# Dot products of a tile dealt into the lookups in two portions of sixteen quads, not four of eight

## What was changed

Within a group of four units, products are issued after unit `u` up to the number `quads[u + 1]`. Before, eight quads came after the second unit of a group and eight after the fourth. Now all sixteen come after the fourth. The number of matmuls, their operands and the order of all other work stay. The last macro, whose lookups come without products between them, is not touched, nor is the tail.

```diff
-            FIRST_QUADS = (0, 0, 8, 8, 16)
-            THEN_QUADS = (16, 16, 24, 24, 32)
+            FIRST_QUADS = (0, 0, 0, 0, 16)
+            THEN_QUADS = (16, 16, 16, 16, 32)
```

## The computation

```python
e = jnp.stack([tbl_0[ids[:, 0]], ..., tbl_26[ids[:, 26]]], axis=1)   # 2048 x 27 x 128
dot = jnp.einsum('bnd,bmd->bnm', e, e)
z = dot.reshape(2048, 27 * 27)[:, pairs_i_below_j]                  # 351 pairs
h = jnp.concatenate([z, dense_ctx], axis=1)
h = jnp.maximum(h @ W_top1 + b_top1, 0.0)                            # 367 -> 512
h = jnp.maximum(h @ W_top2 + b_top2, 0.0)                            # 512 -> 256
y = h @ W_top3                                                       # 256 -> 1
```

## Baseline

| | before |
|---|---|
| time, median of 3 | 383.27 us (382.91 to 385.34) |
| profiled execution, time / span | 382.3 us / 380.5 us |
| TensorE matmuls busy | 346.1 us (91%), 6222 instructions |
| VectorE busy | 259.2 us (68%) |
| GpSimd busy | 252.6 us (66%) |
| ScalarE busy | 159.3 us (42%) |
| share of TensorE in the chain that ended last | 82% |
| pair products (line 319) in that chain | 13% |
| from 60 to 340 us, TensorE waiting for one-hot matrices | 5.0 us, 6 times, longest 1.2 |
| granted TensorE clock, mean | 0.991 |

### Profiler output for the unedited kernel

How to read it: one execution, slowest core, us unless ns; L and a number is a source line. 1 busy time by engine, 2 the same in 40 slices (tenths; PEclk the granted TensorE clock), 3 DMA queues, 4 the chain that set the end, 5 groups by cost and what they waited for, 6 DMA issues and landing times.

```text
span 380.5 us, 13757 instructions
## 1 busy us (share of the span) xinstructions
PE 346.1 (91%) x6222; PEld 315.3 (83%) x6222; DVE 259.2 (68%) x334; ACT 159.3 (42%) x302; POOL 252.6 (66%) x266
## 2 busy tenths in 40 slices
PE   0585699999999999999999999999999999999996
PEld 0574598998899898998899898997999898997785
DVE  3794688889638991879729892779828993673231
ACT  3655644362345333362354425353353525331311
POOL 3888877777777777777777774777657775772000
PEclk9999699999999999999999999999999999999999
DMA  8999844334233442344223431343314331120000
GB/s 184 256 246 231 220 106 102 111 80 113 64 82 87 108 99 51 94 103 107 74 63 103 106 93 43 81 107 94 88 39 112 103 93 54 54 58 23 3 3 2
DMA packets 18494, 36.52 MB, mean 96 GB/s; under 512 B 5676, under 2 KB 7477, under 8 KB 18436
## 3 DMA queue, kind: packets, MB, share of 16 engines
q1 hardware_dynamic: 9844, 18.59, 19.6%
q0 software_dynamic: 8192, 16.79, 17.8%
q10 hardware_dynamic: 400, 0.26, 0.3%
HBM read 35.61 MB, written 0.01 MB: 94 GB/s over the span
## 4 chain that ended last, share of the span: by engine, by line
PE 82%; DVE 7%; DMA 7%; ACT 2%; issue 2%; SPq 1%; ACTq 0%
PE look L302 22%; PE look L304 19%; PE prod L319 13%; PE mlp L332 11%; PE look L282 7%; PE mlp L338 7%; DMA byj<-in_tbl 5%; DVE hot L600 3%; DMA emb<-in_tbl 2%; PE mlp L327 2%; DVE feats L646 1%; DVE table_lo L587 1%; ACT table_hi L463 1%; PE look L332 1%; PE look L338 1%
## 5 line engine op out<-in xcount | busy, mean ns | idle before, releaser
L260 POOL DMA_INDIRECT rows<-in_tbl,index x256 | 251.6, 983 | 92.0 <-issue 76.0
L600 DVE TENSOR_SCALAR hot<-shifted 125x1056 fp32r<-125x1056 f32 (+3 forms) x200 | 207.3, 1074 | 76.6 <-PE look L304 70.3
L302 PE MATMUL look<-hot,table_hi 125*128 125x256 f32 x720 | 182.4, 293 | 22.8 <-DVE table_lo L587 17.2
L304 PE MATMUL look<-hot,table_lo 125*128 125x256 f32 x720 | 174.1, 282 | 0.0
L302 PEld LDWEIGHTS look<-hot,table_hi 125*128 125x128 f32 x720 | 137.6, 191 | 28.7 <-issue 12.9
L304 PEld LDWEIGHTS look<-hot,table_lo 125*128 125x128 f32 x720 | 137.8, 191 | 0.2
L484 ACT ACTIVATE shifted<-id_rows,shifts 125x512 f32<-125x512 int32 (+1 forms) x96 | 61.0, 685 | 69.1 <-DVE hot L600 67.2
L493 ACT COPY emb<-look 128x256 f32<-128x256 f32 (+1 forms) x96 | 35.3, 457 | 67.2 <-PE look L304 48.8
L319 PEld LDWEIGHTS prod<-emb 128*26 128x26 f32 x4096 | 43.4, 103 | 12.8 <-issue 1.7
L319 PE MATMUL prod<-emb 128*26 128x26 f32 x4096 | 53.2, 191 | 0.8 <-issue 0.3
L332 PE MATMUL mlp<-feats_t,w_sb 128*128 128x256 f32 (+3 forms) x192 | 42.8, 373 | 1.4 <-DVE feats_t L608 0.7
(11 more groups left out here) (44 smaller groups left out, 69.2 us busy)
## 6 DMA issues: line engine op xcount, KB each, us to landing
id_rows<-in_ids_t SPq DMA_DIRECT2D x40, 256.0 KB
rows<-in_tbl,index POOLq DMA_INDIRECT x256
emb<-in_tbl SPq DMA_DIRECT2D x8, 448.0 KB
id_rows<-in_ids_t SPq DMA_DIRECT2D x8, 128.0 KB
byj<-in_tbl SPq DMA_DIRECT2D x2, 448.0 KB
byj<-in_tbl SPq DMA_DIRECT2D x1, 560.0 KB
w_sb<-in_w SPq DMA_DIRECT2D x2, 256.0 KB
w_sb<-in_w SPq DMA_DIRECT2D x1, 512.0 KB
```

The costliest lines, as they stand in the source:

```text
L260: nc.gpsimd.indirect_dma_start(out=rows[r][:, i * DIM:(i + 1) * DIM], out_offset=None, in_=tables[f], in_offset=bass.IndirectOffsetOnAxis( ...
L302: nc.tensor.matmul(half, table_hi[k + i][0:ROWS_P, c, :], seen, start=(c == 0 and i == 0), stop=False, skip_group_check=True)
L304: last = nc.tensor.matmul(half, table_lo[k + i][0:ROWS_P, c, :], seen, start=False, stop=(c == CHUNKS[k] - 1), skip_group_check=True)
L600: nc.vector.tensor_scalar(hot[x % HOTS][0:ROWS_P, 0:pieces * PIECE].rearrange("p (a b) -> p a b", b=PIECE), shifted[use % 2][0:ROWS_P, 0:p ...
```

## On the chip

Change in run time: +2.4%.

The changed kernel took 393.85 us, the median of 4 runs (389.78 to 394.44), against 383.57 us for the kernel before beside it (4 runs, 382.91 to 385.34). The ratio is 1.0235, with a 95% interval from 1.0188 to 1.0281: slower by 10.3 us.

The account below looks back on a forecast made before the run. TensorE was taken to bound the kernel, its matmuls busy for 91% of the span. Gain 5.6 us from breaks less 2.1 us in group 0 gave 3.5 us, so 379.8 us, range 375.5 to 385.5 us.

Parts of the forecast that it names:

- The products themselves stay: In all 28 changed groups: only a break inside each goes, the product matmuls remain as they were; nothing in the sum.
- strongest way to the other side: Portions twice as long run dry twice: 0.22 us more for each of 28, 6.2 us, about 386 us; slower chance 0.15.
- The gain: At 28 removed breaks: the first lookup matmul after products holds the chain 0.32 us, not 0.12; 0.20 each, 5.6 us.
- The second loss: Group 0 of six macros: TensorE waits for VectorE's one-hot matrices, 0.35 us short of the gain each, 2.1 us in all.
- the other groups: Outside group 0: VectorE has had the transposes or layers to fill its ring, so no new wait was expected.

## Looking back

### Why the prediction was wrong

The forecast was 379.8 us with a range of 375.5 to 385.5; the kernel took 393.85, against 383.57 before.

Some words for what follows. A portion is the product matmuls that stand together between two other pieces of TensorE's work: eight quads, 64 matmul records, before, and sixteen quads, 128 records, after. A hole is a time over 30 ns within a portion, or right behind it, in which TensorE starts nothing. The changed stretch runs from the first lookup of the second macro to the last macro's group 4; it holds all 28 changed places, took 286.4 us before and grew by 9.9.

**The main cause of the loss is the holes inside the long portions.** TensorE runs some 45 to 60 records at about 8 ns a step in most of them, then stands idle for 0.2 to 0.3 us, again some 25 or 60 records later, and so on. Two portions of eight quads took 2 × 0.78 us, one of sixteen 1.89 us. Over the 28 long portions the holes grew from 5.7 to 17.0 us and the products by 9.0 us, where the forecast had put them down as unchanged. The holes go with the length of a portion. The length per portion went 0.35 us for 32 records, 0.78 for 64, 1.89 for 128 and 5.52 for 256. With portions of four quads they all but vanished (0.4 us). With the sixteen quads moved to the middle of each group they stayed (16.2 us). When the number of matmuls was kept and their columns were halved, the portion still took 1.85 us: the work on the columns is not what it pays for.

**What makes the holes is shown for the long ones.** Three, of 1.3 to 1.6 us, 4.2 us in all over the normal step, begin at instruction 193 of a block of 256 and end 1.4 to 1.7 us after a packet of 16 KB on the instruction queue has landed: they are waits for a block of TensorE's program. For the short ones a supply of instructions that falls behind is the reading that is left, and no run shows it directly. No run varied the weight loads, and the place of the first hole is not fixed (record 43 to 60 in 23 of the 28 portions, 62 to 108 in the others).

**The step that failed** is "The products themselves stay", a term put at nothing. The prediction did see portions of eight quads that took 0.88 and not 0.66 us, and named a supply running dry as its strongest way to the other side, at 386 us. It gave being slower by over 1% a chance of 0.15, and the longer portions nothing in the sum. It also priced them too low, at 0.22 us more for each. Measured, a long portion took 0.32 us more than the two that it replaced, with holes of 0.61 us where they had 0.20. Long waits for a block of instructions were not in it at all.

**The gain was about right.** It had 0.20 us for the return from each of 28 breaks, 5.6 us in all. In the traces a break cost 0.09 at the entry and 0.10 at the return, 5.4 us in all. The first figure came from the one lookup matmul that holds the chain for 0.32 us; what the chain shows there is the price of entry and return together. Joining two portions saved another 0.11 us each time, in the step from the last record to the next operation; it is counted within the 9.0 us.

**The second loss was seen, and mis-sized.** The prediction took 2.1 us off for group 0, where VectorE makes a one-hot matrix in 1.18 us and TensorE uses one in 0.95. The waits inside the lookups of group 0 grew from 1.7 to 6.4 us over the stretch. The chain of the changed kernel shows them:

```profile
226.75 0.23 DVE y_row L664
226.98 0.02 issue
227.00 1.24 DVE hot L600
228.24 0.04 issue
228.28 0.39 PE look L302
...
229.47 0.36 PE look L302
...
230.62 0.55 PE prod L319 x44
```

The third matrix is begun at 227.00 and lets TensorE go at 228.28, the fourth unit follows only at 229.47. In the kernel before, 0.66 us of products stood in the place of this wait, free of charge, as VectorE was making the third matrix meanwhile. The prediction had the finish of the lookups nearly right (4.6 us after the group's start, measured 4.8) but let the sixteen quads begin at once and take 1.4 us; they entered 0.2 us later and took 1.7. So such a group 0 with its products took 6.6 us where 6.0 was forecast and 5.8 was the time before. In the other groups the waits did not grow, as forecast. With group 0 alone changed, seven portions of 28, the kernel took 390.8 us against 383.5: 4.9 us of the 7.1 in the changed stretch are this wait. With group 0 alone put back and the other three groups left long, the wait was back at its size before (+0.2 us), and the kernel took 389.1 us: the long portions alone still lose.

Added up for the changed kernel: 9.0 us longer portions, 4.8 us waits for one-hot matrices, 1.1 us at the transposes (a wait for a block of instructions), 5.4 us gained at the breaks, 9.5 us of the 9.9 by which the stretch grew.

### What to carry to other kernels

A run of very short instructions on TensorE can have a length up to which it has next to no holes; beyond it, it pays for more than its work. Before gathering such work into longer runs, look in the trace for "issue" (idle time for which the profile shows no releaser) at the loads of that line, and compare pieces of equal work (here 0.66 against 0.88 us). In the kernel before, 31 of 56 such pieces had a hole already, and twice the length made it worse. Of the four lengths tried the cut at 64 records was the best (383.5 us, against 388.9 with 32 records, 393.9 with 128 and 432.7, once, with 256), since 32 records have hardly a hole but pay for more breaks. Work dealt into a loop is also padding for the engine that feeds the loop: where the consumer is faster (0.95 us a unit against 1.18), taking the padding out turns it into a wait.

### What the runs showed of the hardware that was not expected

- Holes of two kinds stand in one run of short instructions. The short ones (0.2 to 0.3 us) begin after some 45 to 60 records. The Trainium skill, in "Advanced Engine Details and Errata", section "Engine Queue Depths", gives TensorE a queue of 64 instructions. These 45 to 60 records are 90 to 120 instructions with their loads, and no run here shows that this queue has to do with them. The long ones, up to 3.8 us, stand at instruction 193 of a block of 256 in each of the six kernels that have one over 1.1 us in the products or right behind them. In the kernel with 32 quads in one portion each ends 1.26 to 1.55 us after a packet on the instruction queue has landed. The kernel before has one of 0.48 us at instruction 194, in its tail.
- A product matmul and its load step on by 7 to 8 ns in full flow whether 26 or 13 columns move: at this size, with four tiles of the array in turn, the moving columns made no difference.
- Long holes and falls of the clock went together. In the kernel with one portion of 32 quads the granted clock of TensorE fell from its upper level, 2.4 GHz, to 1.2 GHz six times between the start-up and the end, for 27 us in all, each time during a long hole or at most 1.5 us behind it. One of these falls came about 211.9 us, at the end of a hole of 2.48 us, and layer 1 behind it took 6.77 us in the chain, where the changed kernel's takes 5.39:

```profile
212.00:222.00 10.00, 10.00 (x84) 8.78 (x85) 2.18 (x2) 4.62 (x10) 1.63 (x2) 0.83 0.03 9
```

  This is a window of all engines; the third figure from the end, 0.83, is the mean granted clock. In the changed kernel, with holes of at most 1.6 us, it never fell in that stretch.
